# Two pairs of embedding lookups by row transfers of the sync engine, table halves loaded from ScalarE's queue

### What does this kernel compute?

```python
x = dense_x                                          # 2048 x 13
for W, b in bot:                                     # 13 -> 512 -> 256 -> 64
    x = relu(x @ W.T + b)
E = vmap(lambda tab, ix: tab[ix].sum(axis=1), in_axes=(0, 1), out_axes=1)(emb_tables, sparse_idx)
Tcat = concatenate([x[:, None, :], E], axis=1)       # 2048 x 27 x 64
Z = einsum('bim,bjm->bij', Tcat, Tcat)
R = concatenate([x, Z[:, li, lj]], axis=1)           # 64 + 351 columns
h = R                                                # 415 -> 512 -> 256 -> 1, relu, relu, sigmoid
```

### What does the change do?

Two of the 166 pairs, pair 4 of group 8 and pair 4 of group 14, are no longer gathered by GpSimd. SP loads their row numbers from memory into registers, 32 at a time, and issues one transfer of 256 bytes for each of the 2 x 8 x 128 rows into buffers of their own. Of every 32 rows, a batch follows one of the 84 parts of the split stage whenever four rows a part have come due, ten batches in all; the rest follow after the stage without a pause. Each column of 128 rows has its own semaphore, on which VectorE waits before the sum. The 52 loads of table halves are issued by ScalarE, within its units of counting work, instead of by SP. The places of VectorE's sums are worked out from the number of pairs that GpSimd gathers.

```diff
+ROWS_BY_SP = ((8, 4), (14, 4))
+ROW_SLOTS = 2
+ROWS_AT_ONCE = 32
+ROWS_BESIDE_PART = 4
...
+    by_sp = {fetches.index(f): e for e, f in enumerate(ROWS_BY_SP)}
+    by_pool = [n for n in range(len(fetches)) if n not in by_sp]
+    pool_before = [sum(1 for n in by_pool if n < m) for m in range(len(fetches) + 1)]
...
+    def landed_by(us):
+        gathered_pairs = (us - US_HEAD - US_MARGIN) / US_PAIR
+        return max(n for n in range(len(fetches) + 1) if pool_before[n] <= max(0, gathered_pairs))
...
         @block.sync
         def _(sp):
+            def part_rows(b):
+                return max(0, b - RAW_RING) * ROWS_BESIDE_PART // ROWS_AT_ONCE
...
-            def load_half(k):
-                s, u = uses[k // 2]
-                sp.wait_ge(multiplied, half_end[k - 2])
-                sp.dma_start(table[:, k % 2, :, :].rearrange("p c d -> p (c d)"), split_rows[2 * u + k % 2]
-                             ).then_inc(table_in[k % 2], 16)
+            def fetch_rows(begin, end):
+                for n in range(begin, end):
+                    e, n = divmod(n, rows_per_pair // ROWS_AT_ONCE)
+                    j, a = divmod(n, lanes_at_once)
+                    g, k = ROWS_BY_SP[e]
+                    t, lookup = 2 * k + j // lookups, j % lookups
+                    first = a * ROWS_AT_ONCE
+                    if e >= ROW_SLOTS and n == 0:
+                        sp.wait_ge(summed, fetches.index(ROWS_BY_SP[e - ROW_SLOTS]) + 1)
+                    _, rows = nc.values_load_multi_w_load_instructions(
+                        row_idx[t:t + 1, lookup, g * lanes + first:g * lanes + first + ROWS_AT_ONCE],
+                        engines=[mybir.EngineType.SP], min_val=0, max_val=rows_per_table - 1,
+                        skip_runtime_bounds_check_because="a lookup is a row of its table, as for the reference")
+                    for lane, row in enumerate(rows):
+                        sp.dma_start(rows_in_place[first + lane:first + lane + 1, e % ROW_SLOTS, j // lookups, lookup, :],
+                                     emb[t, bass.ds(row, 1), :]).then_inc(row_landed[e % ROW_SLOTS][j], 16)
...
             for b in range(RAW_RING, first_halves * parts):
                 load_part(b)
+                fetch_rows(part_rows(b), part_rows(b + 1))
...
-            for n in range(2):
-                sp.wait_ge(split_out[n], 16 * MOST_KEPT)
-            for k in range(first_halves, 2 * len(uses)):
-                load_half(k)
+            fetch_rows(part_rows(first_halves * parts), len(ROWS_BY_SP) * rows_per_pair // ROWS_AT_ONCE)
...
-            for n, (g, k) in enumerate(fetches):
-                if n == fetch_end[0]:
+            for n, m in enumerate(by_pool):
+                g, k = fetches[m]
+                if m == fetch_end[0]:
                     pool.wait_ge(ids_ready, 2)
                 if n >= FETCH_RING:
-                    pool.wait_ge(summed, n - FETCH_RING + 1)
+                    pool.wait_ge(summed, by_pool[n - FETCH_RING] + 1)
...
+            def load_half(k):
+                s, u = uses[k // 2]
+                if k < first_halves + 2:
+                    act.wait_ge(split_out[k % 2], 16 * MOST_KEPT)
+                act.wait_ge(multiplied, half_end[k - 2])
+                act.dma_start(table[:, k % 2, :, :].rearrange("p c d -> p (c d)"), split_rows[2 * u + k % 2]
+                              ).then_inc(table_in[k % 2], 16)
...
                     if i + 1 < len(steps):
                         copy_counts(blocks * (i + 1) + r)
+                    if r == 0 and i in half_end and first_halves <= half_end.index(i) + 2 < 2 * len(uses):
+                        load_half(half_end.index(i) + 2)
...
-                    dve.wait_ge(gathered[n % FETCH_RING], 16 * 2 * lookups * (n // FETCH_RING + 1))
+                    if n in by_sp:
+                        e = by_sp[n]
+                        for j in range(2 * lookups):
+                            dve.wait_ge(row_landed[e % ROW_SLOTS][j], 16 * lanes * (e // ROW_SLOTS + 1))
+                        rows = rows_in_place[:, e % ROW_SLOTS, :, :, :]
+                    else:
+                        m = pool_before[n]
+                        dve.wait_ge(gathered[m % FETCH_RING], 16 * 2 * lookups * (m // FETCH_RING + 1))
+                        rows = fetched[:, m % FETCH_RING, :, :, :]
...
-                due = max(summed_to, int(((unit + 1) * US_SPLIT / units_per_half + US_SPLIT - US_MARGIN) / US_PAIR))
+                due = max(summed_to, landed_by((unit + 1) * US_SPLIT / units_per_half + US_SPLIT + US_HEAD))
```

More of the change, by code:

```diff
@@ L32, with dlrm_kernel @@
 US_HEAD, US_PAIR, US_SPLIT, US_STEP, US_DENSE, US_MARGIN = 6.0, 10.1, 24.0, 6.4, 30.0, 14.0
-def dlrm_kernel(nc, dense, sparse_idx, kept_idx, emb, kept_rows, bw0, bb0, bw1, bb1, bw2, bb2, tw0x, tw0z, tb0, tw1, tb1,
+def dlrm_kernel(nc, dense, sparse_idx, row_idx, kept_idx, emb, kept_rows, bw0, bb0, bw1, bb1, bw2, bb2, tw0x, tw0z, tb0, tw1, tb1,
                 tw2, tb2, split_rows, out):
@@ L99, in dlrm_kernel @@
     fetch_end = [sum(1 for f in fetches if f[0] <= g) for g in range(groups)]
+    by_sp = {fetches.index(f): e for e, f in enumerate(ROWS_BY_SP)}
+    by_pool = [n for n in range(len(fetches)) if n not in by_sp]
+    pool_before = [sum(1 for n in by_pool if n < m) for m in range(len(fetches) + 1)]
+    lanes_at_once = lanes // ROWS_AT_ONCE
+    rows_per_pair = 2 * lookups * lanes
     span_units = [blocks * 2 * kept * size for size, kept in SPANS] + [0]
@@ L129, in dlrm_kernel @@
     for g in range(groups):
-        at = max(at, US_HEAD + US_PAIR * (fetch_end[g] - 3))
+        at = max(at, US_HEAD + US_PAIR * (pool_before[fetch_end[g]] - 3))
         for stage in range(STAGES):
-            landed = int((at - US_HEAD - US_MARGIN) / US_PAIR)
+            landed = landed_by(at)
             needed = fetch_end[g] - (tables - kept_of[span_of[g]]) // 2 + len(octets[0]) if stage == 0 else fetch_end[g]
-            before = landed_at_stage[-1] if landed_at_stage else int((at - US_HEAD - US_MARGIN) / US_PAIR)
+            before = landed_at_stage[-1] if landed_at_stage else landed_by(at)
             landed_at_stage.append(min(max(min(landed, before + SUMS_AT[stage]), needed, before), len(fetches)))
@@ L155, in dlrm_kernel @@
         fetched = sb("fetched", [P, FETCH_RING, 2, lookups, dim])
+        rows_in_place = sb("rows_in_place", [P, ROW_SLOTS, 2, lookups, dim])
         sums = sb("sums", [P, SUMS_RING, most_fetched // 2, 2, dim])
@@ L215, in dlrm_kernel @@
         gathered = [sem(f"gathered{k}") for k in range(FETCH_RING)]
+        row_landed = [[sem(f"row_landed{n}_{j}") for j in range(2 * lookups)] for n in range(ROW_SLOTS)]
         summed = sem("summed")
@@ L533, in sum_lookups @@
                         dve.wait_ge(turned, 2 * (g - SUMS_RING) + 2)
-                    dve.wait_ge(gathered[n % FETCH_RING], 16 * 2 * lookups * (n // FETCH_RING + 1))
-                    dve.tensor_reduce(sums[:, g % SUMS_RING, k, :, :],
-                                      fetched[:, n % FETCH_RING, :, :, :].rearrange("p t l d -> p t d l"),
+                    if n in by_sp:
[7 more added lines that the diff above has]
+                        rows = fetched[:, m % FETCH_RING, :, :, :]
+                    dve.tensor_reduce(sums[:, g % SUMS_RING, k, :, :], rows.rearrange("p t l d -> p t d l"),
                                       AX.X, ALU.add).then_inc(summed, 1)
@@ L887 @@
         "sparse_idx": np.asarray(r_sparse_idx),
+        "row_idx": np.asarray(r_sparse_idx).transpose(1, 2, 0),
         "kept_idx": np.asarray(r_sparse_idx)[:, tables - MOST_KEPT:].transpose(0, 2, 1).reshape(-1, P, MOST_KEPT).transpose(1, 2, 0),
```

### What does the profiler show before the change?

The page is one execution under the profiler, slowest core; times in us unless marked ns, Lnnn a source line. Parts: engine busy times, 40 slices in busy tenths (PEclk is TensorE's granted clock), DMA queues, the critical chain, the costliest instruction groups (busy, mean ns, idle before and its releaser), DMA issues.

```text
span 1696.6 us, 35892 instructions
## 1 busy us (share of the span) xinstructions
PE 1399.5 (82%) x14112; PEld 1073.3 (63%) x14112; DVE 1208.4 (71%) x2189; ACT 984.5 (58%) x2078; POOL 1259.9 (74%) x1337
## 2 busy tenths in 40 slices
PE   3777776898999989898887889798988878888865
PEld 1444444677676766677675667577666766666755
DVE  6989988687878678586765576777858766757532
ACT  3556665575756557375654565564746656566533
POOL 7777777777777777777777777777777777777772
PEclk9999999899999999999998999999999999999977
DMA  5666665443434434334332243442424425344210
GB/s 177 205 220 211 212 216 193 145 148 117 142 90 136 141 90 143 108 117 134 92 134 84 84 142 84 141 141 86 141 84 142 142 84 198 123 160 141 85 27 9
DMA packets 67454, 223.44 MB, mean 132 GB/s; under 512 B 26350, under 2 KB 37374, under 8 KB 58957
## 3 DMA queue, kind: packets, MB, share of 16 engines
q1 hardware_dynamic: 22468, 147.93, 23.9%
q0 software_dynamic: 42496, 43.60, 13.0%
q10 hardware_dynamic: 2326, 29.64, 4.2%
HBM read 192.16 MB, written 28.91 MB: 130 GB/s over the span
## 4 chain that ended last, share of the span: by engine, by line
POOL 63%; issue 21%; PE 9%; DVE 3%; DMA 2%; ACT 2%; SPq 0%; POOLq 0%; DVEq 0%
POOL fetched L344 63%; PE kept_ps L689 5%; PE count_ps L671 2%; DVE counts L527 1%; DMA vec<-in_kept_rows 1%; ACT counts L364 1%; DVE sums L535 1%; DVE vec L541 1%; DMA row_ids<-in_sparse_idx 1%; DMA fetched<-in_emb,row_ids 1%; PE work_ps L773 0%; DVE z L592 0%; PE work_ps L758 0%; PE work_ps L699 0%; ACT table L373 0%
## 5 line engine op out<-in xcount | busy, mean ns | idle before, releaser
L344 POOL DMA_INDIRECT fetched<-in_emb,row_ids x1328 | 1258.4, 948 | 405.6 <-issue 403.5
L689 PE MATMUL kept_ps<-table,counts 128*128 128x192 bf16 x8232 | 826.3, 253 | 12.4 <-DVE table L546 6.4
L527 DVE CAST counts<-count_ps 128x784 bf16<-128x784 f32 x672 | 654.0, 973 | 236.4 <-PE count_ps L671 217.7
L364 ACT ACTIVATE counts<-count_ps 128x784 bf16<-128x784 f32 x672 | 552.8, 823 | 363.4 <-PE count_ps L671 334.9
L689 PEld LDWEIGHTS kept_ps<-table,counts 128*128 128x128 bf16 x8232 | 668.4, 100 | 141.1 <-issue 137.7
L671 PE MATMUL count_ps<-code_mask,lo_mask 32*128 32x392 bf16 x2688 | 243.4, 342 | 130.8 <-DVE counts L527 98.7
L535 DVE TENSOR_REDUCE sums<-fetched 128x128 f32<-128x512 f32 x166 | 169.7, 1029 | 155.6 <-DMA fetched<-in_emb,row_ids 155.5
L671 PEld LDWEIGHTS count_ps<-code_mask,lo_mask 32*128 32x128 bf16 x2688 | 82.1, 91 | 257.7 <-issue 226.3
L430 ACT ACTIVATE z<-work_ps 32x56 f32<-32x56 f32 x896 | 229.9, 257 | 14.0
L519 DVE TENSOR_SCALAR code_mask<-ramp,kept_code 128x392 bf16<-128x392 f16 x672 | 227.2, 338 | 0.0
L773 PE MATMUL work_ps<-z,tw0z_sb 128*128 128x128 f32 x896 | 108.5, 284 | 10.2 <-DVE z L592 10.2
(11 more groups left out here) (62 smaller groups left out, 565.6 us busy)
## 6 DMA issues: line engine op xcount, KB each, us to landing
table<-split_rows SPq DMA_DIRECT2D x52, 2352.0 KB
split_rows<-table ACTq DMA_DIRECT2D x12, 2352.0 KB
fetched<-in_emb,row_ids POOLq DMA_INDIRECT x1328
vec<-in_kept_rows SPq DMA_DIRECT2D x84, 224.0 KB
tw0z_sb<-in_tw0z SPq DMA_DIRECT2D x1, 1792.0 KB
row_ids<-in_sparse_idx SPq DMA_DIRECT2D x1, 660.0 KB, 8.9
bw_sb<-in_bw ACTq DMA_DIRECT2D x1, 512.0 KB
tw_sb<-in_tw SPq DMA_DIRECT2D x1, 512.0 KB
```

The costliest lines, as they stand in the source:

```text
L344: pool.indirect_dma_start(out=fetched[:, n % FETCH_RING, t, l, :], out_offset=None, in_=emb_rows, in_offset=bass.IndirectOffsetOnAxis(ap=r ...
L364: act.activation(counts_to(v, 0, 2), counts_from(0, 2), ACT.Copy).then_inc(low_copied, 1)
L527: dve.tensor_copy(counts_to(v, 2, 4), counts_from(2, 4)).then_inc(high_copied, 1)
L689: last = pe.matmul(kept_out(at), counts[:, i % 2, c, :], table[:, k % 2, c, :], start=(at % 2 == 0 and h == 0 and c == 0), stop=(h == 1 an ...
```

### How fast was the old version?

| what | before |
|---|---|
| time, median of 3 runs | 1698.33 us (1696.61 to 1701.49) |
| profiled execution, own time | 1698.88 us |
| profiled execution, span | 1696.6 us |
| TensorE matmul busy | 1399.5 us (82%) |
| VectorE busy | 1208.4 us (71%) |
| ScalarE busy | 984.5 us (58%) |
| GpSimd busy | 1259.9 us (74%) |
| mean granted TensorE clock | 0.954 of full speed |

### What did the forecast say?

The prediction took GpSimd's stream of gathers to bound the kernel: 1698.3 us less 20.0 for 16 gathers gives 1678.3, plus 2 for stalls not absorbed, so 1680 us, with a range from 1672 to 1712.

### What happened to the run time?

Run time went up by 5.0%.

The changed kernel takes 1782.94 us (median of 4 runs, 1781.54 to 1784.34) against 1698.72 us before (here the median of 4 runs): 1.0495 times the time, 95% interval 1.0476 to 1.0514. It is 84 us slower.

A forecast was written before the change was run, and what follows sets the result against it.

The forecast's parts named there:

- GpSimd's stream bounds, and 16 gathers are worth 20 us of it: GpSimd's gather stream: it runs without a pause; removing 16 gathers at 1.251 us each saves 20.0 us.
- A batch of 14 us stalls the stage by a few us, 40 us in all: Split stage: ten batches fall into it, each may stall it by a few us, perhaps 40 us in all.
- The 0.45 us for a row: SP's queue: estimated cost of one row transfer with register work, some 920 us for all 2048 rows.
- the 14 us for a batch: SP's queue: estimated time of a batch of 32 rows, which uses up the raw buffers' lead.
- the four buffers of 3.5 us: Split stage: 84 parts of 3.5 us have four buffers, a lead that a batch of 14 us uses up.
- The 240 us that SP had waited for free buffers: SP in the split stage: its 240 us of waiting for free raw buffers was taken as time for row transfers.
- The ring of eight pairs and the later slack absorb it: Gather ring (eight pairs, 80 us) and later slack: should absorb the split stage's stalls, perhaps 40 us.
- 2 us for what isn't absorbed: Forecast sum: 2 us added for stalls that the gather ring and later slack don't absorb.
- VectorE's slack: VectorE's 155.5 us in 41 waits for gathered rows: taken to leave the consumers room to run 20 us sooner.
- The tail behind the last gather stays as it is: End of the kernel: some 31 us of the last group's work follow the last gather and should not change.
- The half loads on ScalarE cost nothing: ScalarE: the 52 half loads cost it about half a microsecond each, off the path.
- The way to slower: a row costs 1 us and VectorE stands at the second pair: SP's rows after 300 us: second pair complete near 2030 us, end near 2120; limit about 0.69 us a row; slower 0.21.

### Why was the prediction wrong?

The main cause of the 84 us is SP's order in the split stage. SP fetched nine batches of 32 rows between the loads of raw table parts. A batch held the queue for 18.9 us (5.1 us for its row numbers, 13.8 us for its rows; up to 17.3 us for the rows in later batches), the four raw buffers ran dry, and ScalarE stood 12.7 us in the mean for each batch. The last part was issued at 402.5 us instead of 275.3. VectorE's sums, which lie in the same fixed order as the split work, came as late, the ring of eight gathered pairs filled, and GpSimd waited 94.5 us for sums. GpSimd sets the end and has no slack, so what it loses never comes back. With the batches taken out of the stage, and nothing else changed, GpSimd's wait fell to 0.9 us and the time from 1783 to 1728.87 us; with half as many it was 26.3 us and 1720.13 us (one run each). What is left of the loss without batches is another cost: all rows then come later, and VectorE stood 101.3 us for the two pairs. With the two pairs also moved to groups that need them later, no such wait is left and the kernel took 1693.27 us, less than before the change.

The account of the two traces closes: GpSimd's last gather starts 70.7 us later (13.2 us less gathering, 9.4 us less issue, 93.6 us more waiting, together 71.0), and the work behind it is 15.2 us longer, together 85.9 us, the difference of the spans.

Point by point:

- **GpSimd's stream bounds, and 16 gathers are worth 20 us of it.** Right. With the rows fetched after the stage, for pairs needed later, the last gather started at 1645.1 instead of 1665.3.
- **A batch of 14 us stalls the stage by a few us, 40 us in all.** This is the step that failed first. The 0.45 us for a row, register work included, was near (0.43 to 0.54), but the 14 us for a batch are 32 such rows and hold nothing for the loading of the row numbers, 5 us a batch. And the four buffers of 3.5 us were taken for a lead of 14 us, with nothing taken off for a part's landing or for the part in work. In the first stop ScalarE ran dry at 50.76, 7.8 us after SP had issued its last part, resumed at 64.58, 2.75 us after the next part's issue, and had stood 13.8 us. The 240 us that SP had waited for free buffers were no room for a batch either: they lay in 79 waits of 3.0 us in the mean and 14.9 at most, and a batch takes 18.9 us in one piece. The last part came 127 us late, three times the estimate.
- **The ring of eight pairs and the later slack absorb it.** Failed too: the sum put 2 us for what isn't absorbed, and GpSimd lost 94.5 us. The ring took up some 33 us of 80, because it was never empty. Counted in the trace before, 3.1 of its eight pairs were begun and not yet summed when the first sum began at 36.3, and 4.4 at 379.0, behind the split stage, where the sums lie 13 to 14 us apart; so 3.6 pairs, 36 us, were free for a delay. And VectorE's slack, 155.5 us of waits for gathers, is not GpSimd's: VectorE can catch up with GpSimd, but no one gives GpSimd its time back.
- **The tail behind the last gather stays as it is.** Failed (46.5 us instead of 31.3), and it would have held back most of the gain even without the stalls. VectorE's sums stand where the plan takes a pair as landed, and the plan's clock was not moved by the change, so in group 14 VectorE still asked for GpSimd's 163rd and 164th pair. With no rows in the stage and the pairs moved to later groups the kernel took 1693.27 us: 4.5 us gained, the tail 48.5 us. With the sums asked for two pairs later as well, it took 1678.22 us, 19.6 us gained of the 20; the later sums alone, in the kernel before, gave 1698.65 us, nothing. So both are needed.
- **The half loads on ScalarE cost nothing.** Right: moved alone, 1698.12 us, ratio 1.0000 (0.9991 to 1.0010). The Trainium skill, "DMA: Bandwidth & Descriptors", section "Issuing engines are not separate DMA queues", says that issuing from several engines only saves the sequencer's time to start a transfer, usually small beside the transfer; for these loads of 2352 KB the run agrees.
- **The way to slower: a row costs 1 us and VectorE stands at the second pair.** The changed kernel did not end slower in this way. A row cost 0.62 us with its share of the row numbers (1090.53 us for 1760), within the 0.69 us up to which the second pair was to be in time, and neither pair was waited for, also because the stalls had made VectorE late. The danger was near, though: with all rows after the stage VectorE waited 48 and 53 us for the two pairs.

That the stop comes from SP's issue time and not from the rows' traffic was not isolated by a run. It rests on the timelines: of ScalarE's first stop, 50.76 to 64.58, 11.1 us had passed before SP, done with the rows, issued the next part at 61.83, and the stop per batch is about the same with four batches (12.4 us) as with nine (12.7). The DMA engines were also less busy than before in these stretches, 0.53 and 0.43 from 100 to 300 us against 0.64 and 0.63.

### What carries over to other kernels?

SP issued in the order of its program, so that the next part went out 18.9 us after the one before: before small transfers are put between loads that feed a pipeline, compare one whole lump, its address loads included, with the lead of that pipeline's buffers less the landing time (here 18.9 us against a measured lead of 7.8). A delay of the consumer is only absorbed as far as the ring behind the bounding engine is empty, and what the bounding engine loses stays lost, whatever slack its consumer has. And when work is taken off the bounding engine, move the places at which its consumers ask for results as well: here a fixed plan held back 15 of 20 us until it was shifted.

### What did the runs show of the hardware?

Fetching single rows from a queue was dear in the queue's own time. A row of 256 bytes took 0.43 us of SP's time at best, of which the transfer's own entry is 0.225 us, and 0.54 us in other batches of the same kernel; with the row numbers it took 0.62 us over a long stretch, so 128 rows are about 80 us of SP against 1.25 us of GpSimd for one gather of 128 rows.

Loading 32 row numbers into registers stopped SP for 5.1 us: a load of a pointer, 1.2 us, and then one of the numbers, 3.7 us (medians of 64). The Trainium skill, "DMA: Bandwidth & Descriptors", section "Latency and other measured facts", puts the floor of such a load at about 600 ns; the two here took two and six times that.

The 2048 row transfers did not slow the gathers beside them: the median of one gather was 944 ns before and 944 ns in the kernel with all rows after the split stage.
